# Linear attention with a mixture of experts: the query projection of the next block emitted ahead of the output projection

**Profiler page.** How to read it: one execution, slowest core, us unless ns; L and a number is a source line. 1 busy time by engine, 2 the same in 40 slices (tenths; PEclk the granted TensorE clock), 3 DMA queues, 4 the chain that set the end, 5 groups by cost and what they waited for, 6 DMA issues and landing times.

```text
span 5472.4 us, 51655 instructions; the slowest of 8 cores (5451.3 to 5472.4 us)
## 1 busy us (share of the span) xinstructions
PE 4780.4 (87%) x20848; PEld 2061.7 (38%) x20848; DVE 821.9 (15%) x1358; ACT 993.4 (18%) x1464; POOL 157.1 (3%) x318
## 2 busy tenths in 40 slices
PE   3665555476799999999999999999999999999997
PEld 0211111121344444444444444444444444444443
DVE  1223222433100000101101011010010110101101
ACT  0111111222213122031120211302203112021130
POOL 0000000000000000000000000000000000000000
PEclk8676676677899999999999999999999999999999
DMA  4000000100344444444444444444444444444444
GB/s 116 0 0 0 16 16 16 31 0 0 59 74 77 77 77 79 72 80 81 77 81 76 75 81 77 81 78 73 80 77 81 81 73 80 80 77 81 74 75 114
DMA packets 53195, 348.43 MB, mean 64 GB/s; under 512 B 6690, under 2 KB 7202, under 8 KB 13538
## 3 DMA queue, kind: packets, MB, share of 16 engines
q0 software_dynamic: 42416, 310.68, 31.6%
q1 hardware_dynamic: 10546, 34.45, 1.8%
HBM read 647.31 MB, written 8.45 MB: 120 GB/s over the span
## 4 chain that ended last, share of the span: by engine, by line
PE 86%; DVE 7%; issue 2%; ACT 2%; DMA 1%; SPq 1%; DVEq 0%; ACTq 0%; POOL 0%; POOLq 0%
PE pb L694 18%; PE pb L699 18%; PE pb L654 18%; PE pb L660 18%; PE pb L212 2%; PE pb L217 2%; PE pb L285 2%; PE pb L289 1%; PE pb L292 1%; PE pb L295 1%; DVE xsq L248 1%; DVE s_sb L349 1%; PE pb L560 1%; PE pb L338 1%; PE pb L494 1%
## 5 line engine op out<-in xcount | busy, mean ns | idle before, releaser
L694 PE MATMUL pb<-h_sb,ring 128*128 128x512 bf16 x4608 | 1746.4, 379 | 31.8 <-ACT h_sb L670 31.8
L654 PE MATMUL pb<-xn,ring 128*128 128x512 bf16 x4608 | 1747.9, 379 | 0.2 <-DMA ring<-wfc 0.2
L660 PE MATMUL pb<-xn,ring 128*128 128x512 bf16 x4608 | 1747.8, 379 | 0.0
L699 PE MATMUL pb<-h_sb,ring 128*128 128x512 bf16 x4608 | 1746.4, 379 | 0.0
L666 ACT ACTIVATE h_sb<-pb,bfc_sb 128x512 bf16<-128x512 f32 x576 | 395.9, 687 | 3051.3 <-PE pb L660 3051.3
L694 PEld LDWEIGHTS pb<-h_sb,ring 128*128 128x128 bf16 x4608 | 450.8, 98 | 581.7 <-issue 40.1
L654 PEld LDWEIGHTS pb<-xn,ring 128*128 128x128 bf16 x4608 | 451.2, 98 | 545.6 <-issue 2.9
L660 PEld LDWEIGHTS pb<-xn,ring 128*128 128x128 bf16 x4608 | 451.1, 98 | 544.2 <-issue 1.6
L699 PEld LDWEIGHTS pb<-h_sb,ring 128*128 128x128 bf16 x4608 | 450.8, 98 | 541.6
L719 DVE SCALAR_TENSOR_TENSOR gatec<-pb,bpj_sb,gbc 128x512 f32<-128x512 f32 x128 | 96.1, 751 | 3157.6 <-PE pb L699 3157.6
L670 ACT ACTIVATE h_sb<-pb,bfc_sb 128x512 bf16<-128x512 f32 x576 | 395.7, 687 | 54.7 <-ACT h_sb L666 1.5
(11 more groups left out here) (106 smaller groups left out, 1588.1 us busy)
## 6 DMA issues: line engine op xcount, KB each, us to landing
ring<-wfc POOLq DMA_DIRECT2D x144, 1024.0 KB, 8.3
ring<-wpj POOLq DMA_DIRECT2D x144, 1024.0 KB, 8.2
acc<-x_own SPq DMA_DIRECT2D x8, 1024.0 KB
xo_sb<-x_oth SPq DMA_DIRECT2D x4, 2048.0 KB, 9.6
gbc<-gate_dram SPq DMA_DIRECT2D x16, 512.0 KB, 7.1
out<-acc SPq DMA_DIRECT2D x8, 1024.0 KB
wk_sb<-wk POOLq DMA_DIRECT2D x1, 2048.0 KB, 31.5
wv_sb<-wv POOLq DMA_DIRECT2D x1, 2048.0 KB, 46.5
```

What stands on the lines that cost most here:

```text
L654: op("tensor", lambda t, k=k, ml=ml, r=r, bka=bka, hf=hf: t.matmul(pb[bka][:], ring[r][:, k * 512 + ml * 128: k * 512 + ml * 128 + 128], x ...
L660: mm = op("tensor", lambda t, k=k, ml=ml, r=r, bkb=bkb, hf=hf: t.matmul(pb[bkb][:], ring[r][:, k * 512 + ml * 128: k * 512 + ml * 128 + 12 ...
L694: op("tensor", lambda t, m=m, r=r, bka=bka: t.matmul(pb[bka][:], ring[r][:, m * 128:(m + 1) * 128], h_sb[:, m * TH: m * TH + 512], start=( ...
L699: mm = op("tensor", lambda t, m=m, r=r, bkb=bkb: t.matmul(pb[bkb][:], ring[r][:, m * 128:(m + 1) * 128], h_sb[:, m * TH + 512: m * TH + 1024],
```

**Old kernel.**

| | before |
|---|---|
| lowest time, us | 5471.93 |
| profiled execution, time, us | 5473.97 |
| its span on the slowest core (core 4), us | 5472.4 |
| spans of the 8 cores, us | 5451.3 to 5472.4 |
| TensorE (PE) matmul busy | 4780.4 us, 87% |
| VectorE (DVE) busy | 821.9 us, 15% |
| ScalarE (ACT) busy | 993.4 us, 18% |
| chain of waits, share of PE / DVE / issue | 86% / 7% / 2% |
| output projection (L560): idle just before it | 81.9 us, waiting for `gated` |
| mean granted TensorE clock of core 4 | 0.923 |
| four-block stretch | about 985 to 1405 us |

**Reference program.**

```python
xn = _layernorm(x)
# attention branch, xn: [4, 4096, 1024]
q, k, v = split(xn @ w_qkv.T + b_qkv)          # 16 heads of 64
q = silu(q);  k = softmax(k, axis=tokens)
kv  = einsum('bhnd,bhne->bhde', k, v)
out = einsum('bhnd,bhde->bhne', q, kv)
out = _layernorm(out, ln_g, ln_b)
gate = sigmoid((xn @ w_g1.T + b_g1) @ w_g2.T + b_g2)
attn = (out * gate) @ w_out.T + b_out
# expert branch: a shared MLP and 8 routed ones, the top 2 weighted by a softmax gate
x + attn + moe(xn)
```

**Change tried.** The query projection becomes a function. It is called for block 0 ahead of the loop, and for block `tt + 1` inside block `tt`, behind the layernorm and ahead of the gating and the output projection. The instructions themselves, their banks and tiles are the same.

```diff
@@ -483,7 +483,7 @@
             ALU.mult, ALU.mult),
             waits=[(SA, arc)] if tb == 0 else [], inc=(SV, 1))
 
-    for tt in range(4):
+    def emit_q(tt):
         t0 = tt * 512
         qa = None
         for qf in range(NCH):
@@ -501,6 +501,11 @@
                 q_sb[:, qf * 512:(qf + 1) * 512], pb[bk][:], AF.Silu,
                 bias=bq_sb[:, qf:qf + 1]), waits=[(SP, mm)], inc=(SA, 1))
             bank_free[bk] = (SA, qa)
+        return qa
+
+    qa = emit_q(0)
+    for tt in range(4):
+        t0 = tt * 512
         aoe = None
         for c in range(NCH):
             bk = 2 + c % 2
@@ -542,7 +547,8 @@
         emit_ln(lambda c: aol[:, c * 512:(c + 1) * 512],
                 lambda c: aol[:, c * 512:(c + 1) * 512],
                 (4, 5, 6, 7), (lng_sb, lnb_sb), [(SV, aoe)], chunk_tgts=ch_tgts)
-        vgt = None
+        if tt < 3:
+            qa = emit_q(tt + 1)
         for oc in range(NCH):
             vgt = op("vector", lambda v, oc=oc: v.tensor_tensor(
                 gated[:, oc * 512:(oc + 1) * 512],
```

**Predicted.** The prediction took TensorE, in turns with VectorE and ScalarE, to bound the changed part; three moves of 15.66 us less about 0.7 us save 45 us, from 5472 to 5427 us, range 5405 to 5452 us.

**After the run.** New time over old: 0.9913, so faster.

The change made the kernel 0.87% faster: the ratio of its time to that of the kernel before is 0.9913, 95% interval 0.9892 to 0.9933, some 48 us of 5,475. The profiled execution took 5431.1 us, with a span of 5429.6 us on the slowest core (core 2). Some executions of either kernel were disturbed on one die, so the plain medians of all executions, 5475.74 us before and 5528.13 us after, are not compared; the ratio leaves those out.

A forecast was written before the change was run, and what follows sets the result against it.

The forecast's parts named there:

- What bounds the stretch: Where the change acts, TensorE works in turns with VectorE and ScalarE, four times, once per block of 512 tokens.
- the sum: Over the three moved query projections: 3 x (15.66 - 0.7) = 45 us off 5472 us, giving 5427 us.
- Will the projection fit?: In TensorE's 18.91 us idle before the output projection: projection takes 16 to 17.5 us, fits with 1 to 3 us left.
- The fear that the whole gap runs at the lower clock: In the idle gap: 64 matmuls take about 29 us at the lower clock; 5457 us in all; no chance given.
- The price put on that case: Overflow of the gap at the lower clock would leave a gain of some 5 us for each block.
- VectorE paces the gap: In the gap, VectorE gets nothing more to do, and the output projection starts when it did.
- The saving of each move: Each of three moves takes 15.66 us off the path, less about 0.7 us for the last output eviction, no longer hidden.
- The expert stretch: Behind the changed blocks, some 4,040 us to the end; claimed not to change.
- The feared price of a denser TensorE there: In the expert stretch: 2% less granted clock adds 80 us, about 5507 us; slower by over 2% had chance 0.03.

**Why the prediction was right.**

The cause of the gain: TensorE sat idle for 18.9 us in every block while VectorE normalised, and the query projection of the next block, 15.66 us alone on the path, now runs in that time. With the same early projection put ahead of the layernorm the idle of 18.92 us came back and the whole gain was gone (ratio to before 1.001, 0.9993 to 1.0027); with the move made for one block alone the kernel gained 17 us (8 to 26), of some 48 us for three.

- What bounds the stretch: in turns TensorE and VectorE. This was read rightly. With 192 idle-time matmuls added to the kernel before, its time did not change (ratio 0.9999), so the gap was free; the cores' mean granted clock rose from some 0.928 to 0.933, as high as with the change, and gained nothing. One reading was short: of the 15.66 us that the projection stood on the path, not one wait but two were for ScalarE, 0.54 us inside it and 0.98 us behind it. Both lie within the 15.66 us, so the sum does not change.
- Will the projection fit? 16 to 17.5 us were estimated, with 1 to 3 us left, from the same matmuls after an idle elsewhere. It took 16.38, 16.92 and 16.71 us, and 2.61, 2.08 and 2.28 us of idle are left. The fear that the whole gap runs at the lower clock, where 64 matmuls would take some 29 us, did not come true: the granted clock of the gap was 0.50 while it was empty and is 0.81 now that it is filled, so reading the clock of an empty gap as the clock of the work put there would have been too dark. The price put on that case, every us of overflow paid in full, was also too high: with twice the work in the gap the overrun of 11.7 us a block cost some 6 us.
- VectorE paces the gap and is not disturbed: its stretch from the first subtraction to the first gating took 17.92 us after and 17.90 us before.
- The saving of each move, 15.66 us less 0.7 us for the eviction that comes out of hiding: the first to the third key-value matmul now takes 2.03 us instead of 1.39 us, so the price was 0.64 us. The sum forecast 45 us; the three blocks gave 46.5 us and the stretch 47.2 us. So the size came out right by the saving that was forecast, and the 2 us above it were not foreseen.
- The 1.5 us that the sum lacked in the blocks lie in the output projections, 59.02 us instead of 60.56 us together, nearly all in one of them, whose last 57 matmuls took 13.38 us instead of 14.89 us. The granted clock over them was 0.93 (1182.7 to 1196.0 us after) instead of 0.83 (1192.8 to 1207.6 us before), so it rose earlier there. A filled gap alone does not give this: with filler matmuls there and nothing moved, that part stayed at 20.29 us. It came also with one move only, in a block whose own gap was empty. What makes the clock rise earlier is not shown. The rest of the way, 0.6 us, is in the output projection of the fourth block, which took 19.80 us instead of 20.43 us; the gate transposes behind it took 22.8 us in both.
- The expert stretch was taken as unchanged: 4044.0 us before, 4044.4 us after. The feared price of a denser TensorE there did not appear; from 1450 to 5400 us the granted clock is 1.00 on the slowest core of both.

**What to carry to other kernels.**

Look for the idle time of the engine that leads, see which engine paces it, and put there work of the same engine that needs nothing of what is awaited; the worth is the time that this work spent alone on the path, and not the idle that vanishes. Filler matmuls made nearly as much of the idle vanish (from 81.9 us to 34.3 us, against 33.4 us with the change) and saved nothing. The Trainium skill, Perfetto Trace Analysis, Optimization Strategy, says that where the most contended engine changes over time, interleaving such regimes can pay; the trace agrees, with 47.2 us here. Where a gap is followed by instructions that are fed piece by piece (seven matmuls 0.8 us apart), overfilling it can cost less than the overflow: twice the work overran by 11.7 us a block and cost some 6 us, as the instructions behind it then ran without their waits, and at a granted clock of 1.00. Early is not enough: the same 64 matmuls one step earlier, with TensorE's own work behind them, saved nothing.

**What the runs showed of the hardware.**

The slowest core is chosen long before the change acts. Windows of the kernel before, core 4 (the slowest) from 120 to 500 us:

```profile
120.00:500.00 380.00, 232.62 (x708) 77.86 (x706) 104.76 (x210) 44.76 (x66) 0.00 (x0) 0.69 0.00 0
```

And core 3, the fastest, in the same window:

```profile
120.00:500.00 380.00, 231.50 (x730) 77.24 (x728) 106.16 (x212) 47.91 (x71) 0.00 (x0) 0.75 0.00 0
```

In the first stretch, where TensorE works in bursts, core 4 had a granted clock of 0.69 and got through 708 matmuls, core 3 had 0.75 and got through 730. Core 4 came to the first query projection at 985.7 us, core 3 at 963.4 us, and that 22.3 us is about the difference of their spans (5472.4 and 5451.3 us). After the change core 2 was the late one (clock 0.69 there, projection at 989.7 us, span 5429.6 us) while core 4 had 0.75 and 962.7 us and ended at 5403.3 us. So single times of this kernel differ by 20 us and more for a reason outside the change, which is why the stretch was compared. Why one core gets less in the bursts was not tried.

The clock fell where matmuls came singly, and rose again in a dense stream. Back to back, the output projection fed all at once, directly behind 128 dense matmuls, took 0.216 us a matmul (13.82 us for 64, with twice the work in the gap) at a granted clock of 1.00. With the change, the key-value products came one each 0.8 us from 1113.0 to 1119.5 us, at a granted clock of 0.76. The eight matmuls of the gate's first step behind them had 0.50 and stood 0.43 us apart:

```profile
1119.51 3.62 PE L524 MATMUL pb<-xn,wg_sb 128*64 128x512 bf16 x8
```

In block 2 the granted clock was 0.57 while the output projection was fed one matmul each 0.8 us (1177.0 to 1182.7 us), and 0.93 over the dense rest (1182.7 to 1196.0 us). The spacings of 0.216 and 0.43 us go with the two levels, 2.4 and 1.2 GHz. The Trainium skill, TensorE: Matmul & The Clock Gate, section "Wait — 56ns, not 53.3ns?", gives 215.7 ns and 426.7 ns from start to start for 512 columns at those two; the trace agrees.
